# Four late stages of a gated cross-attention stack written as one program of eight segments, with products of the identity in the attentions' TensorE streams

**Profiler page.** How to read it: one execution, slowest core, us unless ns; L and a number is a source line. 1 busy time by engine, 2 the same in 40 slices (tenths; PEclk the granted TensorE clock), 3 DMA queues, 4 the chain that set the end, 5 groups by cost and what they waited for, 6 DMA issues and landing times.

```text
span 2066.8 us, 48076 instructions; the slowest of 8 cores (2045.1 to 2066.8 us)
## 1 busy us (share of the span) xinstructions
PE 1883.6 (91%) x19510; PEld 1455.0 (70%) x19510; DVE 1344.3 (65%) x3622; ACT 1108.5 (54%) x1658; POOL 635.1 (31%) x650
## 2 busy tenths in 40 slices
PE   5999999969999997999999999999997968569699
PEld 3666666748888886777777777777774446456498
DVE  3777777556566654667666767777764878558444
ACT  2555555534444332777777777777774824224221
POOL 3111222015555545223332323333321046243100
PEclk9999999869999998999999999999998966675599
DMA  6000000035453450000000000000001000200100
GB/s 205 9 9 9 9 9 9 3 78 112 95 112 86 90 113 14 5 4 5 8 4 5 5 4 4 5 5 4 2 1 41 1 19 1 103 13 1 41 1 11
DMA packets 33027, 64.87 MB, mean 31 GB/s; under 512 B 5465, under 2 KB 11464, under 8 KB 32040
## 3 DMA queue, kind: packets, MB, share of 16 engines
q1 hardware_dynamic: 31712, 61.43, 11.8%
q10 hardware_dynamic: 1096, 0.37, 0.1%
HBM read 60.70 MB, written 1.08 MB: 30 GB/s over the span
## 4 chain that ended last, share of the span: by engine, by line
PE 67%; DVE 5%; issue 2%; ACT 2%; POOL 2%; DMA 1%; SPq 0%; DVEq 0%; POOLq 0%; ACTq 0%
PE psum L1247 7%; PE psum L1653 5%; PE psum L1605 4%; PE psum L1606 4%; PE psum L1607 4%; PE psum L1225 4%; PE psum L1227 3%; PE psum L1226 3%; PE psum L1619 3%; PE psum L1634 3%; PE psum L1679 3%; PE psum L2493 3%; PE psum L2231 3%; PE psum L1643 3%; PE psum L1686 2%
## 5 line engine op out<-in xcount | busy, mean ns | idle before, releaser
L1910 POOL TENSOR_TENSOR sb_arena<-sb_arena 128x1024 f32<-128x1024 f32 x64 | 122.0, 1906 | 440.6 <-DVE sb_arena L1994 440.6
L1326 POOL TENSOR_TENSOR sb_arena<-sb_arena 128x512 f32<-128x512 f32 x144 | 185.8, 1299 | 214.2 <-DVE sb_arena L1438 134.2
L1438 DVE TENSOR_TENSOR sb_arena<-sb_arena,psum 128x512 f32<-128x512 f32 x160 | 108.6, 686 | 165.9 <-PE psum L1227 116.0
L1982 DVE TENSOR_REDUCE sb_arena<-sb_arena 77x16 f32<-77x1024 f32 (+1 forms) x128 | 154.2, 1205 | 69.9 <-ACT sb_arena L1771 49.6
L1301 ACT ACTIVATE sb_arena<-psum 128x512 f32<-128x512 f32 x160 | 95.7, 598 | 191.5 <-PE psum L1227 188.4
L1605 PE MATMUL psum<-sb_rounded 128*77 128x512 f32 (+1 forms) x384 | 182.4, 475 | 3.9 <-DVE sb_rounded L1975 3.9
L541 ACT ACTIVATE sb_arena<-psum 77x1024 f32<-77x1024 f32 x128 | 130.8, 1022 | 93.7 <-PE psum L428 93.7
L1247 PEld LDWEIGHTS psum<-sb_f_down,sb_arena 128*128 128x128 f32 x1280 | 166.6, 192 | 17.9 <-POOL sb_arena L1326 6.0
L1247 PE MATMUL psum<-sb_f_down,sb_arena 128*128 128x128 f32 x1280 | 169.4, 276 | 2.4 <-POOL sb_arena L1326 2.3
L236 POOL TENSOR_TENSOR sb_ln_ve<-sb_ln_mom,sb_eps 128x4 f32<-128x4 f32 x72 | 20.4, 283 | 453.9 <-DVE sb_ln_mom L230 453.9
L1606 PE MATMUL psum<-sb_rounded 128*77 128x512 f32 (+1 forms) x384 | 152.1, 396 | 0.0
(11 more groups left out here) (302 smaller groups left out, 4470.0 us busy)
## 6 DMA issues: line engine op xcount, KB each, us to landing
sb_arena<-f_spread SPq DMA_DIRECT2D x32, 1024.0 KB
sb_arena<-f_spread SPq DMA_DIRECT2D x2, 2048.0 KB
sb_arena<-in_ctx_T_dram SPq DMA_DIRECT2D x20, 154.0 KB, 2.3
sb_arena<-in_ctx_tok_dram SPq DMA_DIRECT2D x16, 154.0 KB
sb_x<-in_x_dram SPq DMA_DIRECT2D x2, 1216.0 KB, 18.3
sb_x_wide<-in_f_w_dram SPq DMA_DIRECT2D x1, 2048.0 KB, 8.1
sb_arena<-in_f_w_dram SPq DMA_DIRECT2D x4, 512.0 KB, 5.5
sb_x<-in_x_dram SPq DMA_DIRECT2D x1, 1152.0 KB, 13.0
```

The lines of the kernel that those rows point to most:

```text
L1326: pool.tensor_tensor(f.h[c % f.ring], f.prod[c % 2], f.spread[g.u][:, c, :], ALU.mult).then_inc(s["h"], 1)
L1910: pool.tensor_tensor(q, q, f.inv[1].unsqueeze(2).broadcast_to([P, HEADS, f.hd]), ALU.mult).then_inc(s["qn"], 1)
L1982: dve.tensor_reduce(f.ss[j][0:n], f.sq[j][0:n].rearrange("p (h d) -> p h d", h=HEADS), AX, ALU.add).then_inc(s["ss" + e], 1)
```

**Starting point.**

- median of 3 runs: 2064.24 us (2058.43 to 2064.49)
- the profiled execution: its own time: 2068.59 us
- the profiled execution: span of the slowest core (core 0): 2066.8 us
- spans of the eight cores: 2045.1 to 2066.8 us
- busy over the span: TensorE, its weight loads, VectorE, ScalarE, GpSimd: 91%, 70%, 65%, 54%, 31%
- mean granted TensorE clock, die 0 and die 1: 0.932 and 0.937

**Computes.**

```python
x = x + tanh(g_xattn[2]) * L2_xattn(layernorm(x), ctx, ctx, group_prob=fside, mask=mask_1)
x = x + tanh(g_ffn[2])   * L2_ffn(layernorm(x))
x = x + tanh(g_xattn[3]) * L3_xattn(layernorm(x), ctx, ctx, mask=mask_0)
x = x + tanh(g_ffn[3])   * L3_ffn(layernorm(x))

# both attentions: 16 heads of 8 columns
#   q, k, v = x Wq + bq, ctx Wk + bk, ctx Wv + bv
#   p = softmax(q k^T / sqrt(8), masked)     # 128 x 77 for each head and batch; L2: p = p * group_prob
#   out = (p v) Wo + bo

# L2_ffn: 8 experts of 128, gate and up projections, weights from a sigmoid router
#   h = silu(x Wg[e]) * (x Wu[e]);  out = sum_e w[:, e] * (h Wd[e])
#   w: exp(-|s - c| / 0.1) inside a zone of s = sigmoid(x Wr / temperature), else the best two of exp(-|s - c| / 0.3)

# L3_ffn: 8 experts of 512, the best two of the router's logits, softmax of these two
#   out = sum_e w[:, e] * (relu(x W1[e] + b1[e]) W2[e] + b2[e])
```

**Modification.** The four late stages become one class, `Late`, which lists on every engine the order of all the work of the eight segments (four stages, groups A and B). The waits for `stage_done` between them are gone, and each step waits only for what it needs. Weight scalings of all four stages are made on VectorE ahead of the last residual of ffn1; contexts, masks and factors are loaded there too, into a part of `x` that no longer is needed. Up products of the gated stage start in the last halves of attention two; keys, norm, queries, values and first scores of attention three's group A are placed among group B's experts of the gated stage; the mixture of experts starts in the same way behind attention three. PSUM banks and SBUF buffers are shared between the stages. The rounded parts of the feed-forward weights are made by ScalarE and GpSimd within the attentions, where they were made by VectorE at a stage's start (those of the mixture by ScalarE and VectorE). In the attentions TensorE makes six products of the 128 x 128 identity with itself, `IDLE = 6`, into the bank of the turnings, ahead of its wait for the normalised half; nothing reads them.

```diff
 class Attention:
-    PROJECT = 2
     SC, PT, MISC, PV = (0, 2), (4, 5), 6, 7
+    IDLE = 6
...
+    def loads(a, sp):
+
+        k, n = a.k, a.k.OWN * T
+        sp.dma_start(a.cT, k.A["ctx_T"][:, (k.NG - k.OWN) * T * S:]).then_inc(a.ctx_in[0], 16)
+        sp.dma_start(a.mi["attn2"], k.A["mask_q"][:, 0:n, :]).then_inc(a.side_in[0], 16)
+        sp.dma_start(a.gp["attn2"], k.A["fside_q"][:, 0:n, :]).then_inc(a.side_in[0], 16)
+        sp.dma_start(a.mi["attn3"], k.A["mask_k"][0:n, :].partition_broadcast(P)).then_inc(a.side_in[1], 16)
...
-        def turn(g, i):
-            n = (G0 + g.n) * 8 + i
-            hf = i % 2
-            src = a.pg[hf] if w.fside else a.sm[i % 4]
-            pe.wait_ge(s["norm"], n + 1)
-            for q in range(2):
-                wait(pe, s["pT"], 2 * n - 1 + q)
-                for h in range(4):
-                    last = pe.transpose(k.bank(a.PT[q])[0:S, h * P:(h + 1) * P], src[:, 4 * q + h, :], k.ident[:])
-                last.then_inc(s["turned"], 1)
+    def pe_turn(a, pe, w, g, i):
+        k, s, n = a.k, a.s, a.half(w, g, i)
+        src = a.pg[i % 2] if w.fside else a.sm[i % 4]
+        wait(pe, s["pT"], 2 * n - 1)
+        for _ in range(a.IDLE):
+            pe.matmul(k.bank(a.PT[0])[:, 0:P], k.ident[:], k.ident[:], start=True, stop=True)
+        pe.wait_ge(s["norm"], n + 1)
+        for q in range(2):
+            wait(pe, s["pT"], 2 * n - 1 + q)
+            for h in range(4):
+                last = pe.transpose(k.bank(a.PT[q])[0:S, h * P:(h + 1) * P], src[:, 4 * q + h, :], k.ident[:])
+            last.then_inc(s["turned"], 1)
...
+class LateSwiglu(Swiglu):
...
+    G, U, Y, MISC = (0, 2, 4), (1, 3, 5), 7, 6
+    PAIRS = ((0, 1, 2, 0, 1, 2, 0, 1), (2, 0, 1, 2, 0, 1, 2, 1))
...
+    def raw(f, sp):
+        k, w = f.k, f.w
+        sp.dma_start(f.gate, w.gate_source).then_inc(k.s_w["raw"], 16)
+        sp.dma_start(f.up, w.up_source).then_inc(k.s_w["raw"], 16)
+
+    def act_high(f, act):
+
+        act.wait_ge(f.k.s_w["raw"], 64)
+        act.activation(f.gate_h, f.gate, ACT.Copy).then_inc(f.s["high_w"], 1)
+        act.activation(f.up_h, f.up, ACT.Copy).then_inc(f.s["high_w"], 1)
+
+    def pool_low(f, pool):
+
+        pool.wait_ge(f.s["high_w"], 3)
+        pool.tensor_tensor(f.gate_l, f.gate, f.gate_h, ALU.subtract)
+        pool.tensor_tensor(f.up_l, f.up, f.up_h, ALU.subtract).then_inc(f.s["high_w"], 1)
 
...
+class Late:
...
+    def sync(l, sp):
+        k, a, f, e, A, B = l.k, l.attention, l.gated, l.moe, l.A, l.B
+        k.begin(sp, "ffn1")
+        f.raw(sp)
+        sp.wait_ge(l.quant.s["up"], (k.NG - k.OWN) * l.quant.fc)
+        a.loads(sp)
+        f.sync_out(sp, A)
+        sp.wait_ge(f.s["high_w"], 4)
+        f.sync_in(sp, A)
+        f.sync_out(sp, B)
+        sp.wait_ge(a.s["pv"], (l.w2.G0 + 2) * T)
+        f.sync_in(sp, B)
+        sp.wait_ge(f.s["h"], f.W0 + f.w.routed)
+        sp.dma_start(e.w2, k.A["f3_w2"]).then_inc(k.s_w["f3_w2"], 16)
+        sp.wait_ge(f.s["down"], f.C0 + 2 * f.w.chunks)
+        e.raw(sp)
+        e.store(sp, A)
+        e.store(sp, B)
         sp.wait_ge(k.s_out, 16 * k.OWN)
...
+    def pe(l, pe):
+        k, a, f, e, A, B, w2, w3 = l.k, l.attention, l.gated, l.moe, l.A, l.B, l.w2, l.w3
+        s = a.s
+
+        def first_half(w):
+            for i in range(8):
+                if i < 6:
+                    a.pe_scores(pe, w, A, i + 2)
+                else:
+                    a.pe_scores(pe, w, B, i - 6)
+                a.pe_turn(pe, w, A, i)
+                if i in (2, 4, 6):
+                    if i == 2 and w is w3:
+                        pe.wait_ge(f.s["added"], f.G0 + 2)
+                    a.pe_attend(pe, w, A, i // 2 - 1)
+                if i == 1:
+                    pe.wait_ge(s["qT"], w.G0 + 1)
+                    pe.wait_ge(s["va"], w.G0 + 1)
+                    a.pe_keys(pe, w, B)
+                elif i == 2:
+                    pe.wait_ge(s["kT"], w.G0 + 2)
+                    a.pe_values(pe, w, B, a.MISC)
+                elif i == 3:
+                    pe.wait_ge(s["va"], w.G0 + 2)
+                    a.pe_turn_x(pe, w, B)
+                elif i == 4:
+                    a.pe_queries(pe, w, B)
+
+        def second_half(w, prepare):
+            for i in range(8):
+                if i < 6:
+                    a.pe_scores(pe, w, B, i + 2)
+                a.pe_turn(pe, w, B, i)
+                if i in (2, 4, 6):
+                    a.pe_attend(pe, w, B, i // 2 - 1)
+                elif i == 0:
+                    a.pe_attend(pe, w, A, T - 1)
+                if i == 1:
+                    pe.wait_ge(s["qT"], w.G0 + 2)
+                    a.pe_output(pe, w, A)
+                elif i == 5:
+                    pe.wait_ge(s["yt"], w.G0 + 1)
+                    prepare(pe, A, 0)
+                elif i == 6:
+                    prepare(pe, A, 1)
+
+        k.begin(pe, w2.stage)
+        k.weights_in(pe, w2.stage)
+        pe.wait_ge(k.s_prep, k.prepared(e.stage))
+        a.pe_keys(pe, w2, A)
+        a.pe_values(pe, w2, A, a.PV)
+        pe.wait_ge(s["kT"], w2.G0 + 1)
+        a.pe_turn_x(pe, w2, A)
+        a.pe_queries(pe, w2, A)
+        a.pe_scores(pe, w2, A, 0)
+        a.pe_scores(pe, w2, A, 1)
+        first_half(w2)
+        second_half(w2, f.pe_prepare)
+
+        n = a.half(w2, B, 0)
+        pe.wait_ge(s["biased"], n + 7)
+        pe.wait_ge(f.s["high_w"], 4)
+        f.pe_up(pe, A, 0)
+        a.pe_attend(pe, w2, B, T - 1)
+        pe.wait_ge(s["biased"], n + 8)
+        f.pe_up(pe, A, 1)
+        f.pe_prepare(pe, A, 2)
+        pe.wait_ge(f.s["combT"], f.G0 + 1)
+        a.pe_output(pe, w2, B)
+        pe.wait_ge(s["pT"], 2 * (n + 8))
+        for c in range(2, 8):
+            f.pe_up(pe, A, c)
+            f.pe_down(pe, A, c - 2)
+            if c == 4:
+                pe.wait_ge(s["yt"], w2.G0 + 2)
+                f.pe_prepare(pe, B, 0)
+            elif c == 5:
+                f.pe_prepare(pe, B, 1)
+        for c in range(8):
+            f.pe_up(pe, B, c)
+            if c < 2:
+                f.pe_down(pe, A, c + 6)
+            else:
+                f.pe_down(pe, B, c - 2)
+            if c == 1:
+                f.pe_prepare(pe, B, 2)
+            elif c == 3:
+                pe.wait_ge(f.s["combT"], f.G0 + 2)
+                a.pe_keys(pe, w3, A)
+            elif c == 4:
+                pe.wait_ge(s["kT"], w3.G0 + 1)
+                a.pe_turn_x(pe, w3, A)
+            elif c == 5:
+                a.pe_queries(pe, w3, A)
+            elif c == 6:
+                pe.wait_ge(s["qT"], w3.G0 + 1)
+                a.pe_values(pe, w3, A, a.MISC)
+                pe.wait_ge(f.s["prod"], f.chunk(B, 4) + 1)
+                a.pe_scores(pe, w3, A, 0)
+        f.pe_down(pe, B, 6)
+        pe.wait_ge(f.s["prod"], f.chunk(B, 7) + 1)
+        a.pe_scores(pe, w3, A, 1)
+        f.pe_down(pe, B, 7)
+
+        first_half(w3)
+        second_half(w3, e.pe_prepare)
+
+        n = a.half(w3, B, 0)
+        pe.wait_ge(k.s_w["f3_w2"], 16)
+        pe.wait_ge(e.s["w1_l"], e.PIECES)
+        pe.wait_ge(s["biased"], n + 7)
+        e.pe_up(pe, A, 0)
+        a.pe_attend(pe, w3, B, T - 1)
+        e.pe_up(pe, A, 1)
+        pe.wait_ge(s["biased"], n + 8)
+        pe.wait_ge(s["pT"], 2 * (n + 8))
+        for m in range(e.CH):
+            if m + 2 < e.CH:
+                e.pe_up(pe, A, m + 2)
+            else:
+                e.pe_up(pe, B, m + 2 - e.CH)
+            e.pe_down(pe, A, m)
+            if m == 1:
+                e.pe_prepare(pe, A, 2)
+            elif m == 2:
+                pe.wait_ge(e.s["combT"], 1)
+                a.pe_output(pe, w3, B)
+            elif m == 3:
+                e.pe_prepare(pe, A, 3)
+            elif m == 12:
+                pe.wait_ge(s["yt"], w3.G0 + 2)
+                e.pe_prepare(pe, B, 0)
+            elif m in (16, 24, 28):
+                e.pe_prepare(pe, B, {16: 1, 24: 2, 28: 3}[m])
+        for m in range(e.CH):
+            if m + 2 < e.CH:
+                e.pe_up(pe, B, m + 2)
+            e.pe_down(pe, B, m)
...
+    def prepare(l, dve):
+
+        f, e, a = l.gated, l.moe, l.attention
+        for w in (l.w2, l.w3):
+            if w is l.w3:
+                f.dve_prepare(dve)
+            w.scale_queries(l.k, dve)
+            w.gate_output(l.k, dve)
+        e.dve_prepare(dve)
+        a.dve_mask_terms(dve)
+
...
+    def dve(l, dve):
...
+        def first_half(w):
+            for i in range(8):
+                ahead = (A, i + 2) if i < 6 else (B, i - 6)
+                a.dve_mask_scores(dve, w, *ahead)
+                a.dve_sums(dve, w, *((A, i + 1) if i < 7 else (B, 0)))
+                a.dve_softmax(dve, w, *ahead)
+                if i == 0 and w is w3:
+                    stats(B, w.stage, f.s["added"], f.G0 + 2)
+                elif i == 1 and w is w3:
+                    apply(B, w.stage)
+                elif i == 3:
+                    a.dve_values(dve, w, B, a.MISC)
+
```

(106 more changed lines are left out.)

1551 lines of the change are left out of this document (750 added, 801 removed).

**After the run.** Change in run time: -1.3%.

The changed kernel takes 2040.8 us, median, against 2063.5 us for the kernel before in the same comparison: ratio 0.9873, 95% interval 0.9832 to 0.9913. That is faster by 23 us, 1.3% by the ratio and a third of the 71 us that were forecast. One of the four executions of the changed kernel took 2252.25 us with the cores of one die at a lower granted clock, as happens to every kernel here now and then; it is in the median and not in the ratio, which gives 26 us (18 to 35). The profiled execution took 2035.95 us, its slowest core (core 3) 2034.0 us.

A forecast was written before the change was run, and what follows sets the result against it. It took TensorE to bound the gated stage and mixture, VectorE to be busiest in the attentions, and latency to bound the joints. 9 + 26 + 15 + 25 + 4 - 8 = 71 us off 2064.2 gave 1993 us, range 1970 to 2016.

The forecast's parts named there:

- the 26 us for the joint at the gated stage: Attention two's output products to first gated product: of 31.2 us, 26 off, some 5 left waiting for group A's routing.
- the 4 us that it left the attentions to grow: Attentions two and three: 8 us of added VectorE work set against 4 us gained from the identity products.
- 4 us of gain from the products: Attentions two and three: six identity products ahead of each turning gain 2 us in each attention.
- 8 us of added work on VectorE: Inside the attentions: norms, parts and routing on VectorE add about 8 us.
- the step that said that VectorE leaves only a few us: In an attention: VectorE busy 34.3 of 40 us, so a faster TensorE gives back only a few us.
- Their price: Ahead of each turning: six identity products cost about 1.5 us at the low clock, half at the high level.
- The forecast's fear: Attentions: clock stays low, products on the path cost 48 us, the joints' rest is eaten: 2075 us; slower given 0.03.
- Attention two's start was forecast at 9 us: Last product of stage six to attention two's first full turning, 26.4 us: scalings, keys, values leave the chain, 9 off.
- Attention three's was forecast at 15: Norm ahead of attention three to its first turning, 21.8 us: group A's part runs under group B's experts, 15 off.
- The mixture's start was forecast at 25: Ahead of the last stage: a 40 us window has 19.0 us without TensorE, clock 0.50 in the rest; 25 off.

**Why the prediction was right in its direction and three times too large.**

**The main cause.** The gain of 23 us comes from three of the four joints between the late stages, that is the stretches from the last steps of one stage to the first of the next: the start of attention three came 20.0 us closer to the end of the gated stage's products, the mixture's first down product 21.8 us closer to attention three's last turning, and attention two's first turning 6.6 us closer to stage six. Of the 48 us missing to the forecast 71, 28 were lost in the fourth joint and 13 in the attentions: each engine works through its stream in order, and the new streams have waits for slow transfers ahead of ready work, and added work between the halves of a tight pipeline. The step of the forecast that failed first is the 26 us for the joint at the gated stage; the second is the 4 us that it left the attentions to grow.

**The joint between attention two and the gated stage, forecast 26 us off, measured 2 us longer.** The step took the idle gap of 31 us as time to be had, and allowed 5 us for the wait for the routing of group A. From the last turning to the last gated down product it was 74.0 us before and is 76.0 after. The first gated product comes 35 us sooner, but the chunks' down products need the experts' weights, 2 MB that go out to memory and back spread over all partitions. Before, both groups were routed first, and B's weights came in while A's products ran. In the new order TensorE waits 10.1 us for A's weights (all waits of this sentence on the slowest core), and B's norm transpose stands behind A's first down products in the same stream, so that B's routing starts only then; its weights come 16.8 us after GpSimd is ready for them, and TensorE waits 11.8 us. Routing B ahead of A's down products, with nothing left out, cut TensorE's wait for the weights from 18.7 to 4.1 us in the median of the eight cores and the stretch from 76.0 to 63.9 us, and the kernel's ratio to the old one from 0.9873 to 0.9811. Loading stored weights ahead of time gave the same, 62.9 us. So the waits were worth 12 to 13 us. The rest of the forecast was not there to be had with this work in the stretch: TensorE is busy 51 to 53 us in it (48.5 before), because work of attention three was moved into it, and 26 us off would have left 48 us for it. Its mean granted clock there is 0.81 to 1.00, so that a part of these 51 to 53 us is the clock's.

**The attentions, forecast 4 us longer in all, measured 17.** The forecast had 4 us of gain from the products and 8 us of added work on VectorE. Both terms were mis-sized, in opposite ways. The products alone, put into the old kernel, brought the granted clock from between 0.55 and 0.72 to 1.00 (2.4 GHz) on five of the eight cores in attention two and to 0.91 to 0.94 on the other three, and shortened attention two from 65.7 to 60.1 us and three from 61.1 to 57.7, 9 us for the kernel: the step that said that VectorE leaves only a few us was too careful, since at the low clock VectorE had waited 6 us for scores in attention two, and with the products it waits 0.3 where the clock is 1.00. Their price was wrong too: it was read off the turnings, as 1.5 us for six at the low clock and half at the high one; six products take 2.9 and 1.6 us. The work put between the halves, and its order, is the larger term: against the old kernel with the same products the attentions are 15.7 and 10.5 us longer, and in attention two VectorE waits 12.0 us for scores, twice as long as before the change. Two parts of that are shown. The low parts of the weights on GpSimd stand ahead of a half's normalising; left out, attention two fell by 5.3 us, three by 1.7, and the mixture's start, which waits for its own, by 6.5. The projection of group B, with its values ahead of the norm's transpose, makes VectorE and TensorE wait for each other in turn; put back to its old order, the first five intervals between turnings fell from 27.3 to 22.6 and from 27.2 to 24.1 us on one core, the whole attentions by 2.3 and 1.9 us in the median over the cores (75.8 to 73.4, 68.2 to 66.3); the interval of the kernel's ratio, 0.9816 (0.9750 to 0.9881), is too wide to set this apart from the change's 0.9873. The rest, some 8 us in attention two and 7 in three if the two parts add up, was not tried alone and its cause is open. With the old order in place the first interval of each attention still takes 6.0 us, at the low clock, where it is 3.2 in the old kernel with the products; the trace has VectorE busy 6.6 and 8.7 us longer in the two attentions than before, with the norms, parts of the inputs and routings that were put there.

**The products in the new program** are no part of the gain: with them the ratio is 0.9873, without them 0.9897, and the intervals overlap. They shorten attention three from 74.5 to 68.2 us, and attention two, the gated stage and the mixture's start lose 5 us by them. The forecast's fear, that the clock stays low with the products on the path, did not come true either: it is 0.92 and 0.94 in the two attentions (slowest core).

**The other joints.** Attention two's start was forecast at 9 us and gave 6.6. Just ahead of it the change lost 3.1 us that the forecast had put at nothing: GpSimd's clearing of the values' buffers was moved into stage six, where VectorE's two roundings beside it take 2.11 and 1.99 us instead of 0.49 and 0.43, and TensorE waits for them 5.3 us instead of 2.2 on all eight cores. Attention three's was forecast at 15 and gave 20.0: with group A's norm, keys, queries, values and first scores under group B's chunks only 6.2 us stay. The mixture's start was forecast at 25; the joint gave 21.8, and its down products took 3.1 us longer, since preparations stand among them. In sum 71 less 28 (the joint at the gated stage), 13 (the attentions), 2 (attention two's start), 6 (the mixture) and 4 (ahead of attention two, 3.1 of it by the clearing), plus 5 for attention three's start, is 23.

**A theory that fell:** that the attentions are long only because they begin at a clock of 0.50. With 22 more products ahead of attention two's first turning and 10 ahead of three's, three's first two intervals fell from 10.9 to 6.8 us, and the attentions and the kernel stayed as they were (75.9 and 68.8 us; ratio 0.9887). In attention three the fourth and fifth intervals took the time back, where the projection of group B stands; more products and the old order together were not tried.

**What to carry to other kernels.**

When stages are joined into one program, an idle gap at a joint is not the gain: add up what the bottleneck engine must do in the whole stretch (52 us of 76 here), and follow each slow round trip, through memory above all, to the place in the in-order streams that starts it; issue what starts it for the second group before the first group's products that wait. A piece of work put between the steps of a tight pipeline costs what it delays on the other engines, however idle its own engine is: 5.2 us on GpSimd were 5.3 us of attention two, though GpSimd was busy only 51 of its 75 us, and the mere order of one group's projection was worth 4 us in two attentions. Products that only keep TensorE busy are worth trying where it shows a low clock and the next engine waits for it, and to be tried again, on and off, whenever the program around them changes. A small piece of housekeeping that is moved, like the clearing of a buffer, needs the same look at what runs beside it in its new place: it cost 3.1 us here.

**What the hardware showed beyond that.**

The clock: in the changed program without the products the granted clock in attention three was 0.59, though TensorE was busy 63.4 of 76 us, mostly with turnings, scores and small value products; with the products in the old program it was 1.00 at 57.4 of 58 us (core 1). The Trainium skill, "TensorE: Matmul & The Clock Gate", Part 4: PE-mode transpose, says that transposes do not count as busy for the clock in the way products do. The low clock of a well occupied engine agrees; these runs do not separate it, as the products also fill the gaps.

VectorE's operations stretch beside GpSimd's large ones, small ones too. A copy of 8 columns that takes 0.165 us in one group took 2.36 in the other, where GpSimd was making the low parts (changed kernel, core 3; ns min/median/max of the two):

```profile
L2438 DVE COPY sb_arena<-sb_arena x2: 165/1263/2361, 1916.3 to 1956.3; 128x8 f32<-128x8 f32 x2
```

With the low parts left out both take 0.165 us on core 3:

```profile
L2438 DVE COPY sb_arena<-sb_arena x2: 165/166/166, 1906.2 to 1941.1; 128x8 f32<-128x8 f32 x2
```

The two roundings in stage six are the same case with larger operations: each ends 0.3 us behind the clearing beside it. The Trainium skill, "SBUF — State Buffer", SBUF: two separate sides, says that VectorE and GpSimd share one pair of ports under an exclusive lock, when VectorE's operation is in a mode that uses two ports or has two inputs in SBUF, and that the loser is blocked for the whole instruction. The rows agree, with 2.36 us instead of 0.165 and 2.11 instead of 0.49; who was first they do not settle, as the first rounding starts 0.03 us ahead of the clearing.
